# Eight tiles as a straight program, with the embedding gathers, the ids, w1_lo, the dense part and the last tile's top layers rearranged

### What is the reference?

```python
e = stack([tbl_f[ids[:, f]] for f in range(39)], axis=1)         # (1024, 39, 16)
def cin_layer(X0, Xi, W, b):                                     # H = 128
    return einsum('hjk,bjd,bkd->bhd', W.reshape(H, 39, -1), X0, Xi) + b[None, :, None]
x1 = cin_layer(e, e, W0, b0); x2 = cin_layer(e, x1, W1, b1); x3 = cin_layer(e, x2, W2, b2)
z = concatenate([x1.sum(2), x2.sum(2), x3.sum(2)], axis=1)       # (1024, 384)
h = maximum(concatenate([z, dense_ctx], 1) @ W_top1 + b_top1, 0) # (1024, 512)
h = maximum(h @ W_top2 + b_top2, 0)                              # (1024, 256)
y = h @ W_top3                                                   # (1024, 1)
```

### What was edited?

All eight tiles are written out, so no engine branches. The first tile's embeddings have a buffer emb_first and ids of their own; emb is turned and the next ids loaded at another place in SyncE's order, and the gathers are spread over the steps by tables. The w1_lo subtraction is cut in 20 pieces, each behind a count of issued gathers, and a few matmuls on the identity go before the first transposes. The stage that makes x_bd goes before the first layer 0. The dense rows and their weights are padded with zeros from 16 to 128 partitions. The last tile's top layers use several banks, and their first products stand ahead of layer 2. The semaphores' declarations, ScalarE's new last_relu1 and last_relu2 (the same activations, one bank at a time, each with its own wait) and unchanged parts are left out.

```diff
-EARLY = 24
-GATHER_PLACES = [1, 2, 4]
+AHEAD = 18
+W1_PIECES = 20
+WARM, WARM_STEP = 7, 4
+NOW_FIRST = [2, 3, 2, 3, 3, 2, 3, 3, 0, 0, 0, 0, 0, 0, 0, 0]
+NEXT_FIRST = [0, 0, 0, 0, 0, 0, 0, 0, 0, 3, 3, 3, 3, 3, 3, 4]
+NOW = [3, 2, 3, 3, 3, 3, 0, 0, 0, 0, 0, 0, 0, 0, 0, 0]
+NEXT = [0, 0, 0, 0, 0, 0, 0, 3, 2, 3, 2, 3, 2, 3, 2, 2]
...
+        ids_first = sb("ids_first", [P, F], I32)
         ids_tile = sb("ids_tile", [P, F], I32)
-        emb = sb("emb", [P, WRAP * D])
+        emb_first = sb("emb_first", [P, WRAP * D])
+        emb = sb("emb", [P, F * D])
...
-            body(0, True, False)
-            with eng.Fori(1, TILES - 1) as t:
-                body(t, False, False)
-            body(TILES - 1, False, True)
+            for t in range(TILES):
+                body(t, t == 0, t == TILES - 1)
...
-            def load_ids(t, row=None):
-
-                wait(sp, s_gather, t, 16 * F, 0)
-                sp.dma_start(ids_tile[:, :], ids[bass.ds(t * P if row is None else row, P), :]).then_inc(s_ids, 16)
-
-            load_ids(0)
+            def load_ids(t):
+                sp.dma_start(ids_tile[:, :], ids[t * P:(t + 1) * P, :]).then_inc(s_ids, 16)
+
+            sp.dma_start(ids_first[:, :], ids[0:P, :]).then_inc(s_ids_first, 16)
...
-            sp.dma_start(wt1_dense, wt1[3 * H:3 * H + NDENSE, :]).then_inc(s_top, 16)
+            load_ids(1)
+            sp.wait_ge(s_pad, 2)
+            sp.dma_start(wt1_dense[0:NDENSE, :], wt1[3 * H:3 * H + NDENSE, :]).then_inc(s_top, 16)
...
-            def x_f_layout(t, ids_row=None):
-
-
-                wait(sp, s_gather, t, 16 * F, 16 * F)
+            def turn(t):
+
+
+                wait(sp, s_gather, t, 16 * F, 0)
+                wait(sp, s_lay[0], t, 16 * LAYOUTS * QUARTERS // 2, -16 * LAYOUTS)
                 sp.dma_start(turned.rearrange("f b d -> b f d"),
-                             emb[:, 0:F * D].rearrange("b (f d) -> b f d", d=D)).then_inc(s_turned, 16)
-
-                wait(sp, s_lay[0], t, 16 * LAYOUTS * QUARTERS // 2, -16 * LAYOUTS)
-                load_ids(t + 1, ids_row)
+                             emb[:, :].rearrange("b (f d) -> b f d", d=D)).then_inc(s_turned, 16)
+                load_ids(t + 1)
+
+            def x_f_layout(t):
 
                 wait(sp, s_turned, t, 16, 0)
...
                 lay_out(t, 2)
                 load_diagonal(t, 1)
                 lay_out(t, 3)
+                if not first and not last:
+                    turn(t + 1)
                 if not first:
-                    store(t - 1, out_row)
-                load_dense(t, row)
+                    store(t - 1)
+                load_dense(t)
                 load_diagonal(t, 2)
+                if first:
+                    turn(t + 1)
                 if not last:
-                    x_f_layout(t + 1, ids_row)
+                    x_f_layout(t + 1)
                     lay_out(t + 1, 0)
                 load_diagonal(t, 3)
                 if not last:
                     lay_out(t + 1, 1)
                     load_diagonal(t + 1, 0)
...
-            def gather(t, fields):
+            def gather(to, indices, fields, gathered, issued=None):
                 for f in fields:
                     nc.gpsimd.indirect_dma_start(
-                        out=emb[:, f * D:(f + 1) * D], out_offset=None, in_=tables[f],
-                        in_offset=bass.IndirectOffsetOnAxis(ap=ids_tile[:, f:f + 1], axis=0),
-                    ).then_inc(s_gather, 16)
+                        out=to[:, f * D:(f + 1) * D], out_offset=None, in_=tables[f],
+                        in_offset=bass.IndirectOffsetOnAxis(ap=indices[:, f:f + 1], axis=0), engine_sem=issued,
+                    ).then_inc(gathered, 16)
 
...
-                wait(pool, s_ids, t, 16, 16)
-                if isinstance(t, int) and t == 1:
-                    pool.wait_ge(s_x_one, 4)
+                wait(pool, s_ids, t, 16, 0)
                 wait(pool, s_turned, t, 16, -16)
...
+                now, ahead = (NOW_FIRST, NEXT_FIRST) if first else (NOW, NEXT)
+                done, begun = F - sum(now), 0
                 for i in range(GPT):
                     total = slabs(i).rearrange("p s h -> p (s h)")
-                    if i == GPT - EARLY // 3 and not last:
+                    if not last and ahead[i] and begun == 0:
...
                         slot = (AC * i + m) % SLOTS
                         add(t, POOL_STEPS * i + m - 1, total,
                             scaled[:, (slot - 1) % SLOTS, :] if m == 1 else total, scaled[:, slot, :])
-                        if m in GATHER_PLACES and not last:
-
-                            n = GATHER_PLACES.index(m)
-                            if i < (F - EARLY) // 3:
-                                gather(t + 1, [EARLY + 3 * i + n])
-                            if i >= GPT - EARLY // 3:
-                                gather(t + 2, [3 * (i - GPT + EARLY // 3) + n])
-
-            gather_waits(0)
-            gather(0, range(F))
+                        if not last:
+                            n = now[i] * m // POOL_STEPS - now[i] * (m - 1) // POOL_STEPS
+                            gather(emb, ids_tile, range(done, done + n), s_gather)
+                            done += n
+                            n = ahead[i] * m // POOL_STEPS - ahead[i] * (m - 1) // POOL_STEPS
+                            gather(emb, ids_tile, range(begun, begun + n), s_gather)
+                            begun += n
+
+            pool.wait_ge(s_ids_first, 16)
+            gather(emb_first, ids_first, range(F), s_gather_first, s_issued)
             gather_waits(1)
-            gather(1, range(EARLY))
+            gather(emb, ids_tile, range(AHEAD), s_gather)
             tiles(pool, body)
...
+            nc.vector.memset(wt1_dense[:, :], 0.0).then_inc(s_pad, 1)
+            nc.vector.memset(dense[:, :], 0.0).then_inc(s_pad, 1)
...
-            nc.vector.tensor_tensor(w1_lo[:, :], w1_raw, w1_hi[:, :].bitcast(F32),
-                                    ALU.subtract).then_inc(s_w1lo, 1)
+            for n in range(W1_PIECES):
+                js = slice(F * n // W1_PIECES, F * (n + 1) // W1_PIECES)
+                cols = slice(js.start * H, js.stop * H)
+
+                dve.wait_ge(s_issued, F - 1 - W1_PIECES + n)
+                nc.vector.tensor_tensor(w1_lo[:, cols], w1_raw[:, cols], w1_hi[:, cols].bitcast(F32),
+                                        ALU.subtract).then_inc(s_w1lo, 1)
...
-                if i == PAIR:
+                if i == 0:
+                    for half in range(2):
+                        x_bd_copy(0, half, two_banks[half])
+                else:
                     x1_low(0, 0)
                     res0_sum(0, 0)
-                    for half in range(2):
-                        x_bd_copy(0, half, two_banks[half])
...
+            def last_top1(t, ms, k):
+                for m in ms:
+                    cols, to = slice(m * P, (m + 1) * P), last_h1_banks[m][:, 0:P]
+                    if k == 0:
+                        if m == 0:
+                            wait(pe, s_dense, t, 16, 16)
+                            wait(pe, s_ztop0, t, 1, 1)
+                            wait(pe, s_scaled, t, GPT * AC, GPT * AC)
+                            wait(pe, s_res0, t, PPT, PPT)
+                        if m == N1 // P - 1:
+                            wait(pe, s_steps, t, GPT * STEPS, GPT * STEPS)
+                        nc.tensor.matmul(to, wt1_dense[:, cols], dense[:, :], start=True, stop=False)
+                    if k == 1 and m == 0:
+                        wait(pe, s_ztop1, t, 1, 1)
+                    if k == 2 and m == 0:
+                        wait(pe, s_ztop2, t, 1, 1)
+                    ins = nc.tensor.matmul(to, wt1_z[:, k, cols], z_top[:, k, :], start=False, stop=(k == 2))
+                    if k == 2:
+                        ins.then_inc(s_last_h1p, 1)
+
+            def last_top2(t):
+                wait(pe, s_gc, t, GPT, GPT)
+                for k in range(N1 // P):
+                    pe.wait_ge(s_last_h1, k + 1)
+                    for m in range(N2 // P):
+                        ins = nc.tensor.matmul(last_h2_banks[m][:, 0:P], wt2_sb[:, k, m * P:(m + 1) * P], h1[:, k, :],
+                                               start=(k == 0), stop=(k == N1 // P - 1))
+                        if k == N1 // P - 1:
+                            ins.then_inc(s_last_h2p, 1)
+
+            def last_top3(t):
+                for k in range(N2 // P):
+                    wait(pe, s_h2, t, 1, k + 1)
                     ins = nc.tensor.matmul(misc[0:1, 0:P], wt3_sb[:, k:k + 1], h2[:, k, :],
                                            start=(k == 0), stop=(k == N2 // P - 1))
                 ins.then_inc(s_yp, 1)
...
-            pe.wait_ge(s_gather, 16 * F)
+
+            for n in range(F - WARM, F):
+                pe.wait_ge(s_issued, n)
+                for k in range(WARM_STEP):
```

(92 more changed lines are left out.)

### Where does the old version spend its time?

How to read it: one execution, slowest core, us unless ns; L and a number is a source line. 1 busy time by engine, 2 the same in 40 slices (tenths; PEclk the granted TensorE clock), 3 DMA queues, 4 the chain that set the end, 5 groups by cost and what they waited for, 6 DMA issues and landing times.

```text
span 1424.2 us, 26645 instructions
## 1 busy us (share of the span) xinstructions
PE 1314.9 (92%) x6200; PEld 1071.8 (75%) x6200; DVE 1095.7 (77%) x2978; ACT 844.2 (59%) x2833; POOL 1019.1 (72%) x852
## 2 busy tenths in 40 slices
PE   0359999999999999999989999999999999999997
PEld 0247787887878777887778878787778887788876
DVE  2129999689876989678886899769886788958982
ACT  1136676466655666566664666556665666656771
POOL 7689698668975598666986689755986669745660
PEclk9989999999999999999999999999999999999998
DMA  6121311013111121112210031111211122100000
GB/s 219 24 74 45 67 47 46 20 29 71 47 48 43 25 71 43 30 43 48 67 48 22 27 71 47 48 43 24 72 44 28 43 51 65 45 25 22 4 1 0
DMA packets 100438, 65.41 MB, mean 46 GB/s; under 512 B 70854, under 2 KB 77134, under 8 KB 99590
## 3 DMA queue, kind: packets, MB, share of 16 engines
q1 hardware_dynamic: 89513, 60.70, 16.1%
q0 software_dynamic: 10752, 2.77, 2.2%
HBM read 14.04 MB, written 2.24 MB: 11 GB/s over the span
## 4 chain that ended last, share of the span: by engine, by line
PE 75%; POOL 8%; issue 5%; DVE 5%; SPq 2%; DMA 2%; ACT 1%; DVEq 0%; POOLq 0%; ACTq 0%
PE y_act L707 26%; PE y_dve L707 24%; PE cin L698 12%; POOL emb L353 6%; PE misc L741 5%; PE g_ps L731 4%; DVE parts L583 3%; POOL parts L368 2%; DMA ids_tile<-in_ids 2%; SPq L292 2%; PE misc L752 2%; ACT scaled L430 1%; PE misc L762 1%; PE misc L754 1%; PE misc L677 1%
## 5 line engine op out<-in xcount | busy, mean ns | idle before, releaser
L430 ACT ACTIVATE scaled<-y_act,x_bd 128x128 f32<-128x128 f32 x2560 | 720.1, 373 | 477.5 <-PE y_act L707 435.2
L583 DVE SCALAR_TENSOR_TENSOR parts<-y_dve,x_bd,parts 128x128 f32<-128x128 f32 x2432 | 669.4, 341 | 226.5 <-PE y_dve L707 209.4
L368 POOL TENSOR_TENSOR parts<-parts,scaled 128x512 f32<-128x512 f32 x384 | 505.8, 1317 | 138.9 <-ACT scaled L430 126.7
L353 POOL DMA_INDIRECT emb<-in_tbl,ids_tile x336 | 348.4, 1037 | 72.7 <-issue 39.0
L707 PE MATMUL y_act<-w_hi,x_hi 128*128 128x512 f32 x640 | 326.8, 511 | 26.9 <-ACT scaled L430 13.8
L707 PE MATMUL y_dve<-w_hi,x_hi 128*128 128x512 f32 (+1 forms) x640 | 288.8, 451 | 13.2 <-DVE parts L583 12.8
L368 POOL TENSOR_TENSOR parts<-scaled 128x512 f32<-128x512 f32 x128 | 164.6, 1286 | 158.3 <-ACT scaled L430 117.0
L698 PE MATMUL cin<-z,w 117*128 117x256 f32 (+1 forms) x896 | 265.7, 378 | 0.4 <-DVE z L547 0.4
L707 PE MATMUL y_act<-w_lo,x_hi 128*128 128x512 f32 x640 | 255.2, 399 | 0.0
L707 PE MATMUL y_act<-w_hi,x_lo 128*128 128x512 f32 x640 | 254.7, 398 | 0.0
L707 PE MATMUL y_dve<-w_lo,x_hi 128*128 128x512 f32 (+1 forms) x640 | 247.5, 387 | 0.0
(11 more groups left out here) (63 smaller groups left out, 693.4 us busy)
## 6 DMA issues: line engine op xcount, KB each, us to landing
x_lay<-x_f SPq DMA_DIRECT2D x558, 78.0 KB
emb<-in_tbl,ids_tile POOLq DMA_INDIRECT x336
x_diag<-x_bd SPq DMA_DIRECT2D x256, 9.8 KB
g_sb<-in_w_t SPq DMA_DIRECT2D x1, 2496.0 KB, 14.0
w<-in_w_t SPq DMA_DIRECT2D x1, 2496.0 KB, 19.9
turned<-emb SPq DMA_DIRECT2D x7, 312.0 KB, 5.3
x_f<-turned SPq DMA_DIRECT2D x7, 312.0 KB
x_f<-turned SPq DMA_DIRECT2D x7, 128.0 KB
```

Of the source, the lines that this page charges most:

```text
L353: nc.gpsimd.indirect_dma_start(out=emb[:, f * D:(f + 1) * D], out_offset=None, in_=tables[f], in_offset=bass.IndirectOffsetOnAxis(ap=ids_t ...
L368: nc.gpsimd.tensor_tensor(out_, a, b, ALU.add).then_inc(s_pool, 1)
L430: ins = nc.scalar.activation(to[:, k * H:(k + 1) * H], y_act[(AC * i + m) % ACT_BANKS][:, k * H:(k + 1) * H], ACT.Copy, scale=x_bd[:, i, j ...
L583: nc.vector.scalar_tensor_tensor(out=acc, in0=bank[:, k * H:(k + 1) * H], scalar=x_bd[:, i, j:j + 1], in1=acc, op0=ALU.mult, op1=ALU.add). ...
```

### How long did it take before?

| what | before |
|---|---|
| time, median of 3 runs (lowest to highest) | 1425.75 us (1424.41 to 1427.27) |
| profiled execution: its own time / span of its core | 1426.04 us / 1424.2 us |
| TensorE busy | 1314.9 us, 92% |
| VectorE, ScalarE, GpSimd busy | 1095.7, 844.2, 1019.1 us |
| instructions | 26645 |
| first matmul of layer 1 | at 75.06 us |
| TensorE waiting from 110 to 1300 us | on issue 11.9 us (5 times), on VectorE 8.3 us (12 times), on ScalarE 1.6 us (once) |
| chain in the tail: layer 2, first top product (L752, L754), second (L762), third (L770) | from 1398.91 us for 11.67 us, from 1411.11 us to 1416.28 us, 3.18 us, 1.03 us |

### What did the forecast say?

TensorE was taken to bound the kernel, so gains come from where it stands still: 5 + 1 + 13 + 19 + 1 + 5 = 44 us, likeliest 1382 us, range 1372 to 1396.

### Faster or slower?

New time over old: 0.9679, so faster.

The kernel after takes 1379.66 us (median of 4 runs, 1379.27 to 1381.12) against 1425.45 us before (4 runs, 1424.41 to 1427.27): a ratio of 0.9679 with a 95% interval of 0.9663 to 0.9696, or 45.8 us less. The forecast was 1382 us, 1372 to 1396. The profiled execution took 1379.27 us, with a span of 1377.5 us.

The account below looks back on a forecast made before the run.

Parts of the forecast that it names:

- The first tile's long wait: First tile: GpSimd's adds begin late, TensorE waits 11.6 us for ScalarE; emb_first and 18 gathers ahead gain 11 us, clock 2.
- The start: Before the first tile: subtraction in pieces brings the first matmul forward 5.1 us; copying x_bd earlier gives about 1 us.
- The back edges: Loop's turns: a straight program loses all 11.9 us of TensorE's issue waits and 7 us of low clock, 19 us.
- The padded dense product: Dense product padded with zeros to 128 partitions: counted as nothing.
- The tail: Behind layer 2: dense and first top products under other waits, h1, h2 bank by bank, some 4 to 5 us of 12.
- The earlier ids: Loop's turns: earlier ids take away a wait of GpSimd, little of which reached TensorE; 1 us.
- The way to the other side: Eight straight bodies fetched too late, engines stall inside tiles 2.4 us twice or more per tile; about 1440 us; slower 0.02.

### Why was the prediction right in its time, and which of its terms were not?

The time before was 1425.45 us and the time after 1379.66 us. Four causes make nearly all of it, each with a run behind it:

- **The loop's back edges, 14.7 us.** With the eight tiles written out and nothing else changed the kernel before took 1411.1 us instead of 1425.8. Each of five edges had cost TensorE about 2.4 us of waiting on issue, and behind four of them the granted clock is 0.50 for some 3.4 us, as in this stretch of the kernel before:

```profile
401.00:404.40 3.40, 3.40 (x9) 2.40 (x8) 2.72 (x7) 1.09 (x5) 1.39 (x2) 0.51 0.41 107
```

- **The padded dense product, 13.2 to 13.6 us.** Padding alone took the kernel before from 1423.34 to 1410.18 us; on 16 partitions again the kernel after took 1393.27 us.
- **GpSimd in time for the first tile, 15.3 us.** With the w1_lo subtraction whole and 24 of the next tile's gathers behind the first transposes the kernel after took 1394.97 us. That kernel reaches the first tile's layer 2 at 257.2 us; the kernel before reached it at 254.8 us and the kernel after at 242.4 us. So the change itself brought 12.4 us here.
- **The tail, 5.5 us.** With the old tail the kernel after took 1385.18 us.

These add up to about 49 us, 3 more than the change brought. The stages of the profiles say where: 12.4 us up to the first tile's layer 2, where the run above takes away 14.8; 25.3 us from there to the last tile's layer 2, where the edges alone give 12.4 and the padding 11.0 to 12.5; and 9.1 us in the tail. Of the tail the new order is 6.5 us in its profile; the other 2.6 us are the low clock of the profile of before. Whether the timed runs of before had it too isn't shown, but their mean granted clock goes from 0.982 to 0.992, and that of the kernel after from 0.993 to 0.994; if they had, these 2.6 us are in the 14.7 us of the edges and in the 13.2 us of the padding as well.

The steps of the forecast, one by one:

**The first tile's long wait (11 us, and 2 us for the clock): right against the profile that it was read from.** GpSimd reached its first add at 93.8 us before and at 78.75 us after; TensorE's 11.6 us wait for ScalarE went, and the stretch from the first layer-1 matmul to layer 2 of the first tile fell by 12.8 us. The start of that one profile was quick, which made the wait long: with only the loop written out, where TensorE did the start at half clock, the wait was 6.0 us and the stretch 175.7 us, 8.7 us more than in the kernel after.

**The start (5 us for the subtraction in pieces, 1 us for x_bd earlier): wrong, the first layer-1 matmul came no earlier.** The gathers were done and the first transposes begun 5.1 us earlier, as forecast, but the first layer-1 matmul came at 75.44 us instead of 75.06 us. What failed is the step from the gathers' end to that matmul, taken as unchanged. It was 16.2 us in the profile of before and 21.7 us after, since TensorE did this work at half clock: the granted clock was 0.53 between 58 and 72 us against 1.00 before, and a group of four matmuls took 1.91 us instead of 1.02. The changed code isn't shown to be at fault: without the matmuls on the identity the time was the same, 1380.17 us, and with the old start and only the loop written out the same group took 1.91 us as well. At half clock in both, the gathers' head start is worth 4 to 5.5 us: with the subtraction whole and the gathers late the first transposes came 3.9 us and that matmul 5.5 us later than in the kernel after. Before, though, a quicker start would have brought little: in the straight program alone and with the padding alone the first layer-1 matmul came 3.7 and 5.7 us later than in the profile of before, and layer 2 of the first tile at 254.5 us in both, as against 254.8 us. GpSimd's first add came at 92.8 to 93.8 us in all three, which is what that point follows: a quicker start only made the wait for it longer. In the kernel after this is over, but not by much: GpSimd stands idle 3.15 us before its first add, so of a start 5 us quicker at most about 3 us would have come through, by our estimate. Start and first tile together were forecast at 19 us; layer 2 of the first tile came 12.4 us earlier. Making x_bd before the first layer 0 was not run by itself, and the profiles don't show its 1 us either way: from the first transposes to the first layer-1 matmul, at half clock and without the matmuls on the identity, the new order took 22.1 us and the old one 20.8 us (loop written out) and 22.3 us (padding alone).

**The back edges (19 us): the mechanism right, the size a third too large.** The term held 11.9 us on issue and 7 us of low clock. In the straight program the time fell by 14.7 us, and the five periods with an edge shrank by 12.6 us. What was missed: a standing TensorE lets VectorE catch up. Without the edges TensorE waited 15.9 us for VectorE in that part of the run, against 6.8 us with them. The part for the clock held: between layer 2 of the first and of the last tile TensorE's busy time fell by 8.0 us with the same matmuls, its idle time by only 4.5 us. So it is the 11.9 us on issue that was too large, and not the 7 us.

**The padded dense product (nothing): wrong, the largest miss.** The forecast looked at no row for it. In a tile the four first top products with the dense part took 4.7 us of TensorE with 16 partitions and 3.2 us with 128; seven tiles give about 10 us of the 13 to 14 us. The rest is not less waiting: on 16 partitions again the kernel after took 12.5 us more between layer 2 of the first and of the last tile, 12.3 us of it busy time of TensorE. Some 2 us of that lie outside the four groups and were not traced further. The Trainium skill, TensorEngine Tiling (Array Packing), Key Properties, states that changing the tiling mode drains TensorE; the trace fits that, in that 0.42 us pass from the start of a 16-row product to the next 128-row matmul and 0.14 us from a 128-row one, but no run here shows that the 16-row product changes the mode. The Trainium skill, TensorE: Matmul & The Clock Gate, Why this matters for your kernels, gives a lone matmul of 32 rows the time of one with 128. Between neighbours of 128 rows that does not hold here: the 16-row product cost 0.36 us more each time, and the measurement decides.

**The tail (5 us): right.** With the old tail the time is 5.5 us more, though not all by the order of the products: layer 2, whose code is the same, took 11.94 us with the old tail and 9.66 us with the new one, at a granted clock of 0.74 and 0.92. The profiles of before and after differ by 9.1 us in the tail. Of that 2.6 us are the low clock of the profile of before behind layer 2, where the second product took 3.18 us; with the old tail in the kernel after it took 2.07 us.

**The earlier ids (1 us):** not run alone, so neither shown nor refuted.

**The way to the other side, eight bodies of straight code that come too late and stall each engine inside the tiles (about 1440 us):** it did not happen. In the kernel after TensorE has no wait on issue in layer 1 at all.

The total came out within 2.4 us of the forecast by luck, because the misses cancel. The forecast of 44 us had 4 us too much for the edges (19 against 14.7) and 7 us too much for start and first tile together (19 against 12.4), and left out 13 us for the padding.

The subtraction that delays a gather is a case of the Trainium skill, SBUF — State Buffer, section "SBUF: two separate sides", which says that VectorE, in an operation with two inputs from SBUF as this one has, and a GpSimd operation that reads SBUF (a gather reads its ids there) share one pair of ports as an exclusive lock, with the loser blocked for the whole instruction. The trace agrees in the times: one gather took 6.07 us beside the 5.36 us subtraction, and 0.97 us beside a piece of 0.43 us.

What stays open: why the start, past the first transposes, ran at the full clock in the one profile of before and at half clock in all seven others (of the padding alone this is told by the matmuls' durations), and why the tail's clock was lowest there too. Open is also which of the three parts of GpSimd's earlier start (the subtraction in pieces, the buffer of its own, 18 gathers ahead instead of 24) brought how much of the first tile. The distance of consecutive 512-column matmuls fell from 0.2335 to 0.2296 us in the kernel after. Neither the straight program (0.2335) nor the padding alone (0.2334) does it, and it is no part of the gain that can be seen: the kernel after on 16 partitions has it, and its periods (163.8 us) are those of the straight program alone (163.7 us), while the distances from layer-0 matmuls to the next matmul add up to 17.0 us in one of its tiles (0.8 us of them waiting for VectorE) against 15.5 us there. It wasn't followed further.

### What carries over to other kernels?

Where TensorE is busy over 90% of the time, look for the places where it stands still and for the odd shape among its matmuls: here each 16-row product between 128-row ones cost 0.36 us more than the same product padded with zeros. Price a removed wait by what the next engine in line will take back: here 9.1 of the 11.9 us of waiting at the back edges came again as waits for VectorE, while the time at half clock behind them was won whole. Before two gains in the start are added, look how much earlier the next engine in line is ready, and which clock the stretch between them had in more than one profile. And check an experiment that takes a part out again by stages: one here ended 2.4 us behind the kernel before at the point that it was to restore.

### What did the runs show of the hardware that was not expected?

- An fp32 product of 16x128 among 128-row ones delays what is around it by 0.36 us in all against the same product with 128 rows. With four of them a tile padded the time fell by 13.2 us in one kernel and by 13.6 us in another.
- 28 small matmuls ahead of the transposes shortened the transposes themselves (the first group from 1.03 to 0.62 us, though the record gives a granted clock of 1.00 for both), and did not keep the clock from falling to 0.50 some microseconds later. The whole kernel gained 0.5 us by them.
- The clock's record can be wrong in the start: with the padding alone it gives 1.00 from 62 to 82 us, but the four-matmul groups there take 1.91 us, as where it gives 0.50 (kernel after, 62 to 66 us), and not 1.02 us as in the profile of before. The durations are the better witness.
- Behind four of five back edges of the loop the granted clock is 0.50 for some 3.4 us, after a wait of TensorE of 2.0 to 2.8 us; in the straight program it stays at 1.00 between 395 and 425 us, and TensorE has no wait on issue past 80 us.
